# Cross attention with scores on 32 contraction rows, fp32 keys of two batch elements side by side, and values made in turned layout

### What does this kernel compute?

```python
def _L0_xattn_ref(q, k, v, Wq, bq, Wk, bk, Wv, bv, Wo, bo):
    B, LQ, _ = q.shape                       # 64, 32, 128
    LKV = k.shape[1]                         # 257
    qh = (q @ Wq + bq).reshape(B, LQ, HEADS, D_K).transpose(0, 2, 1, 3)
    kh = (k @ Wk + bk).reshape(B, LKV, HEADS, D_K).transpose(0, 2, 1, 3)
    vh = (v @ Wv + bv).reshape(B, LKV, HEADS, D_K).transpose(0, 2, 1, 3)
    scores = jnp.einsum('bhqd,bhkd->bhqk', qh, kh) * scale
    attn = jax.nn.softmax(scores, axis=-1)
    out = jnp.einsum('bhqk,bhkd->bhqd', attn, vh)
    concat = out.transpose(0, 2, 1, 3).reshape(B, LQ, D_MODEL)
    return concat @ Wo + bo
...
x = x + _L0_xattn_ref(_layernorm(x, axis=-1), ctx_512, ctx_512, ...)   # with biases
x = x + _L0_attn_ref(...)      # self attention
x = x + _L0_ffn_ref(...)       # experts
x = x + _L1_xattn_ref(_layernorm(x, axis=-1), ctx_512, ...)            # the same without biases
x = x + _L1_attn_ref(...)
x = x + _L1_ffn_ref(...)
```

### Which lines change?

The heads of four groups lie on four quarters of 32 partitions. The scores of one group contract only these 32 rows, in `qbd` of 128 columns instead of 512 for an element, and all four products of an element are issued after one wait for all exponentials of the element before. The context of two batch elements lies on the two halves of the partitions, loaded once instead of twice. Keys are fp32 products of 64 rows for two elements side by side, with no split. Values come from 32 products for two elements, the context as weights (128x32) and a weight matrix of 64 columns as the moving side, so that they arrive already turned; the copy `VT` and the turn on VectorE go. `VB` is filled by one quarter on ScalarE and three on GpSimd. The turn of the probabilities is one instruction of 1024 columns instead of two of 512. The weighing runs two elements behind the scores instead of one. The value bias becomes part of one addition to X. In the diff, `spread_rows` is merged into `weigh`.

```diff
+        self.ctx = [sb(f"ctx{n}", [P, 2, KVP]) for n in range(2)]
+        self.VB = [sb(f"vb{n}", [P, BT * KB * G, J, DH]) for n in range(2)]
...
-def split_high(nc, pool, s, B, t, p):
-def split_low(nc, pool, s, B, t, p):
...
+def load_context(sp, s, B, W, t, p):
+    wait(sp, s["ctx_loaded"], 16 * t)
+    wait(sp, s["v_mm"], 2 * (t - 1))
+    sp.dma_start(B.ctx[p][:, :, :], W["ctx"][:, bass.ds(2 * t, 2), :]).then_inc(s["ctx_loaded"], 16)
...
         @block.gpsimd
+            def spread_values(t, p, m, quarters):
+                if quarters[0] == 1:
+                    wait(pool, s["pv_done"], 4 * (t - 2) + 2 * m + 2)
+                    pool.wait_ge(s["v_copied"], 2 * t + m + 1)
+                for j in quarters:
+                    block, values = block_of(p, m, j)
+                    nc.gpsimd.tensor_tensor(block, values, zero[quarter[j], :].unsqueeze(2).broadcast_to([32, 64, DH]),
                                             ALU.add).then_inc(s["v_pool"], 1)
+                    pool.wait_ge(s["v_pool"], 3 * (2 * t + m) + j)
+            def queries(t, p):
                 wait(pool, s["pair_scored"], 8 * (t - 1))
                 nc.gpsimd.tensor_tensor(
+                    qbd[p][:, :, :, :],
+                    QT[:, ds(P * t, P)].rearrange("p (b q) -> p b q", b=BT).unsqueeze(2).broadcast_to([P, BT, J, S]),
+                    con["qmask"].unsqueeze(1).unsqueeze(3).broadcast_to([P, BT, J, S]),
+                    ALU.mult).then_inc(s["qbd_ready"], 1)
...
+                    if b == 0 and not last:
+                        if first:
+                            pool.wait_ge(s["q_ready"], 4)
+                        queries(t + 1, 1 - p)
                     if b == 0 and not first:
+                        spread_values(t, p, 1, (1,))
+                    if b == 1 and not first:
+                        spread_values(t, p, 1, (2, 3))
+                    if b == 2 and not last:
+                        spread_values(t + 1, 1 - p, 0, (1, 2))
+                    if b == 3 and not last:
+                        spread_values(t + 1, 1 - p, 0, (3,))
...
         @block.scalar
+            def key_copies(t, p, m):
                 wait(act, s["pair_scored"], 8 * (t - 1))
+                act.wait_ge(s["k_mm"], 2 * t + m + 1)
+                nc.scalar.activation(KT[p][:, 2 * m:2 * m + 2, 0:KV], pj[:, :, 0:KV], ACT.Identity,
+                                     bias=bias[:, 1:2] if biased else 0.0).then_inc(s["k_ready"], 1)
+            def value_copies(t, p, m):
+                wait(act, s["v_act"], 2 * (t - 1) + m + 1)
+                wait(act, s["v_pool"], 3 * (2 * (t - 1) + m + 1))
+                act.wait_ge(s["v_mm"], 2 * t + m + 1)
+                nc.scalar.copy(VS[:, 64 * m:64 * m + 64, :], pj[:, 0, :].rearrange("p (k d) -> p k d", d=DH)
+                               ).then_inc(s["v_copied"], 1)
+            def spread_values(t, p, m):
+                nc.scalar.copy(*block_of(p, m, 0)).then_inc(s["v_act"], 1)
...
                     if not last:
-                        (key_copies if b % 2 else value_copies)(t + 1, 1 - p, b // 2)
+                        (value_copies if b % 2 else key_copies)(t + 1, 1 - p, b // 2)
+                    if b == 2 and not last:
+                        spread_values(t + 1, 1 - p, 0)
+                    if b == 0 and not first:
+                        spread_values(t, p, 1)
...
         @block.vector
+            def turn(n, q):
+                dve.wait_ge(s["exp_done"], 4 * n + 4)
+                wait(dve, s["pv_done"], n - 1)
+                nc.vector.transpose(probsT[q][:, :, :], probs[q][:, :, 0:256]).then_inc(s["p_transposed"], 1)
...
                     maximum(n, b % 2, 0)
                     maximum(n, b % 2, 1)
-                    turn(n, b % 2, 0)
+                    if not begins:
+                        inverse(n - 1, 1 - b % 2)
+                        turn(n - 1, 1 - b % 2)
...
         @block.tensor
+            def keys(t, p, m):
+                if m == 0:
+                    pe.wait_ge(s["ctx_loaded"], 16 * t + 16)
+                wait(pe, s["v_copied"], 2 * t + m)
+                rows = [slice(CW * h, CW * h + CW) for h in range(2)]
+                for h, r in enumerate(rows):
+                    last = nc.tensor.matmul(pj[:, h, 0:KV], wk[r, :], ctx[p][r, m, 0:KV], start=True, stop=True)
...
+            def values(t, p, m):
+                pe.wait_ge(s["k_ready"], 2 * t + m + 1)
...
+                for k in range(KB):
+                    for j, r in enumerate(quarter):
+                        last = nc.tensor.matmul(pj[r, 0, 64 * k:64 * k + 64], ctx[p][:, m, 32 * k:32 * k + 32],
+                                                wv[:, j, :], start=True, stop=True)
+                last.then_inc(s["v_mm"], 1)
             def score(t, p, b):
                 n = 4 * t + b
+                wait(pe, s["exp_done"], 4 * n)
+                for g in range(G):
+                    last = nc.tensor.matmul(sc[g // 2][:, g % 2, 0:KV], qbd[p][quarter[g], b, :, :],
+                                            KT[p][quarter[g], b, 0:KV], start=True, stop=True)
+                    if g % 2:
                         last.then_inc(s["pair_scored"], 1)
...
                     score(t, p, b)
+                    if b == 0 and not early(t, 2):
+                        output(t - 2, p)
                     if b >= 2:
+                        weigh(t, p, b - 2)
                     elif not first:
+                        weigh(t - 1, 1 - p, b + 2)
                     if not last:
+                        (values if b % 2 else keys)(t + 1, 1 - p, b // 2)
```

More of the change, by code:

```diff
@@ L170, in __init__ @@
     def __init__(self, nc, cx):
[L171 to L175, removed]
+        sb = lambda n, sh: cx.enter_context(nc.sbuf_tensor(f"cross_{n}", sh, F32))
@@ L215, in before @@
             for n in range(2):
-                pool.wait_ge(zeroed, n + 1)
-                nc.gpsimd.memset(B.VB[n][:, :, :, :, :], 0.0).then_inc(zeroed, 1)
+                nc.gpsimd.memset(B.VB[n][:, :, :, :], 0.0).then_inc(zeroed, 1)
             pool.wait_ge(zeroed, 3)
[L219 to L236, removed]
+    return before, None, lambda sp: load_context(sp, s, B, W, 0, 0)
 def cross_attention(nc, cx, norms, name, X, XNT, con, W, s, B):
@@ L273, in cross_attention @@
         block = mem.enter_context(nc.Block())
+        quarter = [slice(32 * k, 32 * k + 32) for k in range(4)]
+        q_banks = [sc[0][:, 0, :], sc[0][:, 1, :], sc[1][:, 0, :], sc[1][:, 1, :]]
         def tiles(eng, tile):
@@ L283, in tiles, with block_of @@
             tile(T - 1, 1, False, True)
+        early = lambda t, n: isinstance(t, int) and t < n
+        def block_of(p, m, j):
+            r, c = quarter[j], slice(64 * m, 64 * m + 64)
+            return VB[p][r, c, j, :], VS[r, c, :]
         @block.sync
         def _(sp):
-            load_context(sp, s, B, W, 1)
-            with sp.Fori(2, T) as t:
-                load_context(sp, s, B, W, t)
+            for t in range(1, T):
+                load_context(sp, s, B, W, t, t % 2)
         @block.gpsimd
@@ L324, in tile @@
+                    con["qmask"].unsqueeze(1).unsqueeze(3).broadcast_to([P, BT, J, S]),
+                    ALU.mult).then_inc(s["qbd_ready"], 1)
+            pool.wait_ge(s["q_ready"], 1)
+            queries(0, 0)
+            pool.wait_ge(s["qbd_ready"], 1)
+            for m in range(2):
+                spread_values(0, 0, m, (1, 2, 3))
             def tile(t, p, first, last):
-                splits = not (isinstance(t, int) and t + 2 >= T)
                 for b in range(BT):
@@ L329, in tile @@
                     wait(pool, s["rl_done"], n - 1)
[L331 to L344, removed]
@@ L354, in tile @@
+                    if b == 0 and not last:
+                        if first:
+                            pool.wait_ge(s["q_ready"], 4)
+                        queries(t + 1, 1 - p)
                     if b == 0 and not first:
                         pool.wait_ge(s["spread_ready"], 2 * n + 2)
-                        spread_values(t, p, 1)
                         if not last:
-                            pool.wait_ge(s["v_pool"], 2 * t + 2)
-                    if b in (0, 3) and not last:
-                        c = 0 if b == 0 else 2
+                            pool.wait_ge(s["qbd_ready"], t + 2)
+                        spread_values(t, p, 1, (1,))
@@ L372, in tile @@
-                    if b == 2 and not last:
-                        if not splits:
-                            pool.wait_ge(s["spread_ready"], 2 * n + 2)
-                        spread_values(t + 1, 1 - p, 0)
+                        spread_values(t + 1, 1 - p, 0, (1, 2))
+                    if b == 3 and not last:
+                        pool.wait_ge(s["spread_ready"], 2 * n + 2)
+                        spread_values(t + 1, 1 - p, 0, (3,))
             tiles(pool, tile)
@@ L413, in _ @@
```

(159 more changed lines are left out.)

178 lines of the change are left out of this document (44 added, 134 removed).

### Where does the old version spend its time?

The page is one execution under the profiler, slowest core; times in us unless marked ns, Lnnn a source line. Parts: engine busy times, 40 slices in busy tenths (PEclk is TensorE's granted clock), DMA queues, the critical chain, the costliest instruction groups (busy, mean ns, idle before and its releaser), DMA issues. The chain is left out here.

```text
span 1135.9 us, 39968 instructions
## 1 busy us (share of the span) xinstructions
PE 919.1 (81%) x14428; PEld 791.6 (70%) x14429; DVE 787.8 (69%) x1782; ACT 638.2 (56%) x2010; POOL 653.8 (58%) x717
## 2 busy tenths in 40 slices
PE   2799999999689999796993899998999445549983
PEld 1678877788578889654992788787877334439872
DVE  6678788878677777653647688887888664566544
ACT  2788988888534444342422788888888321214330
POOL 4888888888222222134752888888887132027772
PEclk9899999999899999976996899999999776559996
DMA  7111111110400000010125110111110000101124
GB/s 225 35 26 39 37 31 25 37 37 2 168 2 1 0 0 0 1 38 14 49 77 220 44 37 24 37 37 30 26 37 3 2 1 1 37 17 49 51 47 134
DMA packets 24521, 47.67 MB, mean 42 GB/s; under 512 B 4800, under 2 KB 16576, under 8 KB 23808
## 3 DMA queue, kind: packets, MB, share of 16 engines
q1 hardware_dynamic: 20480, 38.56, 11.3%
q0 software_dynamic: 3968, 8.13, 2.6%
HBM read 39.47 MB, written 7.21 MB: 41 GB/s over the span
## 5 line engine op out<-in xcount | busy, mean ns | idle before, releaser
L428 ACT ACTIVATE x_probs<-x_sc,x_nmax 128x257 f32<-128x257 f32 x512 | 236.0, 474 | 66.8 <-DVE x_nmax L495 64.3
L572 PE MATMUL x_sc<-x_kt,x_qbd 128*128 128x257 f32 x1024 | 252.5, 390 | 4.3 <-ACT x_probs L428 2.8
L503 DVE STREAM_TRANSPOSE x_probsT<-x_probs 128x512 f32<-128x512 f32 x256 | 179.5, 701 | 82.5 <-ACT x_probs L428 79.3
L572 PEld LDWEIGHTS x_sc<-x_kt,x_qbd 128*128 128x128 f32 x1024 | 179.2, 191 | 39.0 <-ACT x_probs L428 13.4
L495 DVE TENSOR_REDUCE x_nmax<-x_sc 128x2 f32<-128x514 f32 x256 | 164.8, 673 | 22.9 <-PE x_sc L572 22.2
L307 POOL TENSOR_TENSOR x_qbd<-x_qt,consts 128x512 f32<-128x512 f32 x128 | 136.1, 1063 | 41.5 <-DVE x_qt L449 11.1
L408 ACT COPY cross_vb<-x_vs 32x512 f32<-32x512 f32 x192 | 117.4, 611 | 3.2
L591 PE MATMUL x_oacc<-x_probsT,cross_vb 128*32 128x32 f32 x8192 | 98.0, 199 | 11.2 <-DVE x_probsT L503 10.5
L428 ACT ACTIVATION_READ_ACCUMULATOR x_probs<-x_sc,x_nmax 128x1 f32 x512 | 103.9, 203 | 0.0
L1226 POOL DMA_INDIRECT f_rows<-inbox,source x62 | 63.8, 1030 | 69.4 <-POOLq L962 48.5
L558 PE MATMUL x_pj<-cross_ctx_hl,cross_whi 128*128 128x258 f32 x256 | 81.6, 340 | 25.9 <-POOL cross_ctx_hl L204 23.9
(11 more groups left out here) (227 smaller groups left out, 1847.8 us busy)
## 6 DMA issues: line engine op xcount, KB each, us to landing
cross_ctx_raw<-in_ctx SPq DMA_DIRECT2D x64, 258.0 KB, 3.8
w<-in_f_w SPq DMA_DIRECT2D x1, 3456.0 KB, 12.9
w<-in_f_w SPq DMA_DIRECT2D x1, 3072.0 KB, 10.6
inbox<-rows SPq DMA_DIRECT2D x2, 1024.0 KB, 4.5
rows<-f_outbox SPq DMA_DIRECT2D x8, 256.0 KB, 4.1
w<-in_f_w SPq DMA_DIRECT2D x1, 1728.0 KB, 18.6
w<-in_f_w SPq DMA_DIRECT2D x1, 1536.0 KB, 13.9
x<-in_x SPq DMA_DIRECT2D x2, 512.0 KB, 4.6
```

Source lines behind the costliest of these rows:

```text
L428: nc.scalar.activation(probs[q][:, j, :], sc[j // 2][:, j % 2, 0:KV], ACT.Exp, bias=nmax[q][:, j:j + 1], accum_out=sums[q][:, j:j + 1]).th ...
L503: nc.vector.transpose(probsT[q][:, 2 * h:2 * h + 2, :], probs[q][:, 2 * h:2 * h + 2, 0:256]).then_inc(s["p_transposed"], 1)
L572: last = nc.tensor.matmul(sc[j // 2][:, j % 2, 0:KV], qbd[p][:, b, G * j:G * (j + 1), :], KT[p][:, b, 0:KV], start=True, stop=True)
```

### What were the times without the change?

| | |
|---|---|
| median of 3 runs | 1138.14 us (1135.7 to 1138.61) |
| the profiled execution, own time / span | 1137.67 us / 1135.9 us |
| busy share PE, PEld, DVE, ACT, POOL | 81%, 70%, 69%, 56%, 58% |
| 150 to 200 us (first cross attention): PE, DVE, ACT, POOL busy | 46.70, 40.37, 44.44, 42.28 us of 50; granted clock 1.00 |
| 760 to 800 us (second): the same | 37.06, 32.46, 32.39, 33.45 us of 40; granted clock 1.00 |
| mean granted TensorE clock of the span | 0.91 |

### What was predicted before the run?

The prediction took as bound a loop in which the next scores wait for all four exponentials, 3.5 us an element against 3.88. Saving 47 us there and 10 us at the starts, 1138 - 57 = 1081 us, range 1055 to 1112.

### Faster or slower?

The edit cost 12.5% of the run time.

The changed kernel takes 1280.55 us (median of 4 runs, 1276.72 to 1283.37) against 1138.24 us: a ratio of 1.1253, 95% interval 1.1216 to 1.1291. It is 142 us slower. The profiled execution has a span of 1276.9 us and a mean granted clock of 0.76; before it was 1135.9 us and 0.91.

What follows compares the result with a forecast made beforehand.

Steps and rivals of the forecast that it cites:

- Four products on 32 rows run together, 0.65 us: TensorE's scores in the cross attentions: four products of 257 columns in row groups, estimated at 0.65 us an element.
- A loop of scores, maximum, four exponentials and return sets 3.5 us for an element: Cross attentions: next scores wait for all four exponentials; 3.5 us against 3.88, saving 47 us over 128 elements.
- The return: Last part of the loop, from the four exponentials back to the next scores, priced at 0.15 us.
- the scores until the maximum: First part of the loop: scores 0.65 us, then start of the maximum 0.15 us.
- The two starts save 10 us: Each stage's start loses splits, split weights and four of six first value copies: about 5 us a stage.
- ScalarE, GpSimd and TensorE have room beside that loop: Per element, TensorE was priced at about 2.9 us and GpSimd at 3.2, with ScalarE's copies cut; the loop ends last.
- The strongest way to slower: Row groups do not overlap, 4.1 us an element, 1165 us; lower clock similar; chance of slower in all 0.09.

Runs made afterwards that it cites:

- the kernel of 1099 us: The changed kernel with a place of its own for column 256 of every tile and TensorE's tiles written out: 1099.08 us, ratio 0.9666 to the kernel before.

### Why was the prediction wrong?

**The outcome and its main cause.** The change made the kernel 142 us slower (1280.55 after 1138.24 us). The main cause is where VectorE ends the tile before. ScalarE copies column 256 of the next tile's values into one of two small buffers, behind the exponentials of the third element, and must wait until VectorE has read that buffer. Before, VectorE read it behind the second element, in good time, and ScalarE never stood idle for it. The change put this reading behind the maxima and the turn that come with the fourth element. So ScalarE held back the fourth element's exponentials for some 3.3 us, in 28 of the 32 tiles (104.4 us of idle time ahead of the small copy), and TensorE idled and lost its clock. With this one call moved ahead from the fourth to the third element, and nothing else, the kernel took 1140.47 us, 140 us less, a ratio to the kernel before of 1.0011 (0.9993 to 1.0029).

**The second cause.** TensorE's loop over two tiles grew from about 1300 to about 1780 records: in a tile 446 passes of products where it had 324, each with its weight load. Before, the loop ran from 120 to 270 us with one packet of instructions fetched; after, it fetched 30, and TensorE stood still for about 3.5 us at the jump back, 35.5 us in 10 recorded waits. With TensorE's tiles written out in place of the loop, it fetched about as much (26), without these waits. Alone that brought the changed kernel from 1280.55 to 1249 us. With the first cause removed by a place of its own for column 256, it brought it from 1134.91 to 1099.08 us; with the call moved ahead, from 1140.47 to 1098.82 us. The Trainium skill, "Runtime: NRT & Kernel Launch", section "Instruction fetch mechanics", says that TensorE's instruction memory holds 2048 instructions, refilled in 16 KiB blocks, and that a taken branch to a target outside the current window of two blocks stalls until the target's block is fetched. The packets of 16 KB and the stall agree with it. The window of two blocks does not: the loop before, of about 1300 records, jumped back without fetching and without such a stall. Where between 1300 and 1780 records, with the waits between them, the limit lies was not tried.

**The price of the clock.** A part of the loss is the wait itself, a part the lower clock that followed. In the changed kernel the granted clock was 0.70 from 100 to 280 us. With both causes removed the same products ran at 1.00 for 100 us on end, TensorE busy for 80 of them: not the small products lower it, but the idle stretches. With TensorE's tiles written out, the kernels with and without the wait of ScalarE (1249 and 1099 us) differ by 150 us. About 92 us of it are the wait itself, an estimate from 3.3 us in each of 28 tiles; that leaves some 58 us for the clock. Ten products of no use put into the idle time of each tile, with the wait left in, gave back 48 us (1200.8 us), with a clock of 0.96 where it was 0.66 in two stretches. They were in the way of other products in at least one tile, and from 100 to 200 us the clock came back to 0.88 only. So the clock cost 48 us or somewhat more, and how the 150 us divide is known no better than that.

**The forecast, point by point.**
- *Four products on 32 rows run together, 0.65 us.* Right, but for 0.07 us: eight passes take 0.72 us at full clock, where they took 1.9 to 2.0 us.
- *A loop of scores, maximum, four exponentials and return sets 3.5 us for an element, where it was 3.88: 47 us.* Right in kind. Where no stall stands in it, the loop is 0.83 + 0.72 + 1.85 + 0.24 = 3.64 us. The return was taken at 0.15 us from the end of the fourth exponential, but the read of its sum ends 0.09 us later, and the 0.15 us come after that; the scores until the maximum were taken at 0.80 and measured 0.83. Yet the average over both stages, from the first maximum to the last, was 4.02 us an element before and not the 3.88 of the stretch that was read; in the kernel of 1099 us, without the two stalls, it was 3.72. So the loop gave 38 us (511.2 us became 472.9).
- *The two starts save 10 us.* The sum had no term for the ends of the stages. From the last maximum of a stage to its last output product it took 5.7 and 5.8 us before, and 9.0 us in either stage of the kernel of 1099 us: 6.5 us lost. The weighing that runs two elements behind, and not one, may do this; no run tried it. So the kernel of 1099 us is 18 us above the forecast by about 9 us in the loop, 6.5 us in the ends, and a rest not accounted for. These are errors of size; they did not make the change slower.
- *ScalarE, GpSimd and TensorE have room beside that loop.* Right in busy time (73, 70 and 80 of 100 us once the stalls are gone). This is the step that failed all the same: the prediction added up busy times and took the longest dependent chain of one element as what ends last, and did not follow the waits that come once in a tile. Such a wait stood in 28 tiles; in one of them, read from the timeline, the element with it took 6.84 us and the one before it 3.56. VectorE's new order and ScalarE's order stood in the whole diff: ScalarE's exponentials of the fourth element stand behind the small copy, the copy waits for VectorE's end of the tile before, and VectorE does that only after the maxima of the fourth element.
- *The strongest way to slower: the groups do not overlap, or an idler TensorE gets a lower clock, 1165 us.* The first did not happen. The second did, but as a follower of stalls that were not foreseen, and the result lies 115 us above its price. Nor is the price worked out: with scores of 1.9 us ahead of the maxima, the loop's own terms add up to 4.8 us an element and about 1250 us, not to 4.1 and 1165.
- *A loop body keeps its cost when it grows.* Not said, but assumed: the sum had no term for instructions. At the jump back the larger loop cost 32 us of the changed kernel, and 36 to 42 us once the first cause was gone.

### What carries over to other kernels?

For each wait of an engine, write down after which item of the other engine's new order the signal comes, also for the small ones that occur once in a tile: here a copy of four columns, 0.16 us long, cost some 3.3 us of everybody's time in 28 of 32 tiles, and through the clock at least half as much again. When TensorE of a tuned kernel has idle stretches of some us, look at the granted clock before looking at the products. And a loop body that grows may no longer run without being fetched again: count the instruction packets inside the loop in the profiles before and after, and try the loop written out.

### What did the runs show of the hardware?

- An idle gap recorded as "issue", 3 to 4.7 us at TensorE's jump back, came with instructions fetched inside the loop (30 packets in 150 us); the shorter loop showed 1 packet and no such gap. Without a jump, 35 packets came in the same 150 us of the kernel of 1099 us, with gaps of at most 1.4 us. Over the whole span it was 127 packets for the tiles written out, 147 for the changed loop and 46 for the loop before.
- A stretch of 5 us with TensorE busy for 1.75 us was followed by 11 us at the 1.2 GHz level with TensorE busy for 10.96 us. Scores of 0.72 us took 1.24 us there, the 64 records of the value products 1.94 us in place of 1.10.
- One turn of 128x1024 takes 1.21 us, two of 128x512 took 0.70 us each. One copy of 128x514 with a bias from PSUM on ScalarE takes 0.70 us, where 128x258 took 0.49 us.
